# Masked attention of a fused transformer kernel: another order of the steps of a tile on four engines

## The chip, the cores and the metric

The kernel runs on one core of a Trainium2 chip. The metric is the time of the core on the device, in microseconds (us), as the median of several executions. The engines are TensorE (PE; its weight loads are shown apart as PEld), VectorE (DVE), ScalarE (ACT), GpSimd (POOL) and SyncE (SP), which here issues transfers. They run side by side, each through its own queue in order, and wait for one another by semaphores.

## What is computed

Four blocks follow one another on `x` (2 x 2048 rows of 512 values): attention with rotary positions, a quantised feed-forward, the masked attention in which the change lies, and a routed layer of eight experts. The third, cut to what matters:

```python
Q = split_heads(layernorm(x) @ Wq.T + bq)        # 16 heads of 32
K = split_heads(ctx @ Wk.T + bk)                 # 128 keys
V = split_heads(ctx @ Wv.T + bv)
scores = einsum('bhqd,bhkd->bhqk', Q, K) / sqrt(32)
scores = where(mask, 1e-09, scores)
attn = softmax(scores, axis=-1)
x = x + merge_heads(einsum('bhqk,bhkd->bhqd', attn, V)) @ Wo.T + bo
```

## The kernel before

The masked attention goes over 32 tiles of 128 rows, two tiles to a chunk, 16 chunks; the first two, the two in the middle and the last four chunks are written out, the others are loops (`all_chunks`). Each engine has a function `body` with its own list of steps for a tile; these lists, and the semaphores, set the order. A tile's way:

- TensorE makes the 16 heads' scores (`scores`, L2155) into four PSUM banks, `score_ps`, one bank for four heads (128 columns each). There is one such set, so the scores of a tile wait until all exponentials of the tile before have read it (`exped`, raised twice a tile).
- VectorE masks two banks (L1984, a predicated copy in place) and takes their negated row maxima (L1987), then the same for the other two: `find_tops`, which raises `top_ready`.
- ScalarE takes 16 exponentials of 128 columns, head by head, each with its sum (`exponentials`, L1851).
- VectorE inverts the sums by halves of eight heads (`invert`, L1993), and GpSimd multiplies the exponentials of a half by them (`scale`, L1801, raises `scaled`).
- TensorE turns the weights four heads at a time (`turn_probs`, L2202, users PT0 to PT3), ScalarE copies them out of PSUM (`turned_probs`, L1845), TensorE weighs the values (`weigh`, L2218, user W), ScalarE rounds the result to its high part (`attn_high`, L1858), VectorE takes the low part (`attn_low`, L2003), and TensorE makes the output product from three partial products (`output`, L2131 to L2133, user O), which VectorE adds to the rows (`add_out`, L1999).

Beside that a tile brings work for later ones: two of four query projections of the next chunk (`project`, L2131 to L2133, users Qa and Qb, copied out by `queries`, L1841), the normalisation of a row tile (`norm_stats`, `norm_row` on VectorE, `deviation` L1789 and `add_bias` L1795 on GpSimd) and its turning (`turn_x`, L2138, user T) with a high part by ScalarE (`x_high`, L1837) and a low part by VectorE (`x_low`, L1976). In the last chunk a gate product (user L) takes the projections' place.

All those PSUM users other than the scores take turns in four banks, in the order that `plan` gives: a user waits until the one four places ahead of it has been emptied, by the engine that `EMPTIED_BY` names. For a tile the order is Qa, PT2, PT3 (second half of the tile before), O (two tiles before), W (the tile before), Qb, T, PT0, PT1 (first half of this tile), and then the scores of the next tile.

ScalarE's list for a tile is Qa, PT2, PT3, three groups of four exponentials, the weighed values, the fourth group, Qb, x, PT0, PT1. VectorE's is both halves of `find_tops`, `add_out`, first `invert`, `norm_stats`, `attn_low`, statistics of the output row (`row_stats`), `norm_row`, second `invert`, `x_low`.

Of the kernel before, what the change touches and what calls it, by code (L numbers as in the profile page):

```python
# [1607 lines left out]
def masked_and_expert_stage(nc, io, xres, front_offset, ident, seen, masked, router):  # L1608
# [5 lines left out]
    with ExitStack() as stage:  # L1614
# [40 lines left out]

        EMPTIED_BY = {"W": "dve", "Qa": "act", "Qb": "act", "L": "gate", "T": "dve", "O": "dve",
# [6 lines left out]
        def plan(n):  # L1663
# [6 lines left out]
            for t in range(NT if left(n) else NT + 2):  # L1670
# [22 lines left out]
        DVE_STEPS = 4 * NT  # L1693
# [35 lines left out]
        probsT = nc.alloc_sbuf_tensor_at("c_probsT", [P, H1, P], F32, offset=masked.turned_offset)  # L1729
# [6 lines left out]
        HALF = H1 // 2  # L1736

# [11 lines left out]
        with nc.Block() as block:  # L1749
            @block.sync  # L1750
            def _(sp):
                def body(n, j, b, b_before, b_next):
                    if not isinstance(n, int) or n >= 1:

                        sp.wait_ge(top_ready, 2 * NT * (n - 1) + 1)
                    c = n % MASK_CPB
                    sp.dma_start(masks[:, j], io["mask"][bass.ds(c * MASK_CHUNK, MASK_CHUNK), :].rearrange("(t p) k -> p t k", p=P)).then_inc(ld_mask, 16)
# [23 lines left out]
            def _(pool):  # L1781
# [52 lines left out]
            def _(act):  # L1834
# [8 lines left out]
                def turned_probs(full, out, h):  # L1843
                    act.wait_ge(bank_full, full)
                    nc.scalar.copy(probsT[:, QUADS * h:QUADS * h + QUADS, :].rearrange("p h t -> p (h t)"), out[:]).then_inc(freed["act"], 1)  # L1845

                def exponentials(tile, t, h):
                    act.wait_ge(top_ready, 2 * tile + h // 2 + 1)
# [37 lines left out]
                def body(n, j, b, b_before, b_next):  # L1886
                    for t, s in enumerate(plan(n)):
# [5 lines left out]
                        if isinstance(n, int) and tile == 0:  # L1893
                            for h in range(4):
                                exponentials(0, 0, h)
                            for h in (0, 1):
                                turned_probs(here(f"PT{h}").full, here(f"PT{h}").out, h)
# [5 lines left out]
                            continue  # L1903
                        if "Qa" in s:
                            queries(1 - j, 2 * t, here("Qa").full, here("Qa").out)

                        if "PT2" in s:
                            for h in (2, 3):
                                turned_probs(here(f"PT{h}").full, here(f"PT{h}").out, h)
# [12 lines left out]
                        if "PT0" in s:  # L1922
                            for h in (0, 1):
                                turned_probs(here(f"PT{h}").full, here(f"PT{h}").out, h)
# [22 lines left out]
            def _(dve):  # L1947
# [30 lines left out]
                def find_tops(tile, j, t, pair):  # L1978

                    part = score_ps[:, 2 * pair:2 * pair + 2].rearrange("p h g k -> p (h g) k")  # L1980
                    shape = [P, 2 * QUADS, KEYS]
                    dve.wait_ge(score_full, tile + 1)
                    nc.vector.memset(held[:, 1:2], 0.0)
                    ch.step(nc.vector.copy_predicated(part, masks[:, j, t, :].unsqueeze(1).to_broadcast(shape),  # L1984
                                                      tiny[:].unsqueeze(2).to_broadcast(shape)))
                    ch.wait()
                    nc.vector.tensor_reduce(minus_top[:, 2 * pair:2 * pair + 2].rearrange("p h g -> p (h g)"), part, AX.X, ALU.max,  # L1987
                                            negate=True).then_inc(top_ready, 1)

# [45 lines left out]
                def first_step():  # L2035

                    dve.wait_ge(ld_mask, 16)
                    find_tops(0, 0, 0, 0)
                    find_tops(0, 0, 0, 1)
# [8 lines left out]
                    find_tops(1, 0, 1, 0)  # L2048
                    find_tops(1, 0, 1, 1)
# [4 lines left out]
                def body(n, j, b, b_before, b_next):  # L2054
                    if left(n, 2):
                        ch.base, ch.k = n * DVE_STEPS + head, 0
                    for t, s in enumerate(plan(n)):
# [5 lines left out]
                        if isinstance(n, int) and n == LAST and t == NT:  # L2063
                            dve.wait_ge(experts.out_full, 1)
# [8 lines left out]
                        if t < NT and not second:  # L2073
                            if t == 0:
                                dve.wait_ge(ld_mask, 16 * (n + 1))
                            find_tops(tile, j, t, 0)
                            find_tops(tile, j, t, 1)
                        if "O" in s:
                            add_out(use(n, j, t, "O"), tile - 2)
                        if t < NT and not second:  # L2080
                            invert(tile, t, 0)
                        if s["N"]:
                            norm_stats(tile + 2 * NT + 1, (t + 1) % 2)
                        if "W" in s:
                            attn_low(use(n, j, t, "W"), tile - 1)
                        if "O" in s:
                            row_stats(use(n, j, t, "O"), tile - 2)
                        if s["N"]:
                            norm_row(tile + 2 * NT + 1, (t + 1) % 2)
                        if t < NT:  # L2090
                            invert(tile, t, 1)
                        if "T" in s:
# [24 lines left out]
            def _(pe):  # L2117
# [94 lines left out]
                def weigh(u, probs_turned, b):  # L2212
# [3 lines left out]
                    for g in range(QUADS):  # L2216
                        for h in range(4):
                            last = nc.tensor.matmul(out[h * DH1:(h + 1) * DH1, g * P:(g + 1) * P], vals[:, b, 4 * g + h, :], probsT[:, QUADS * h + g, :],  # L2218
# [3 lines left out]
                def body(n, j, b, b_before, b_next):  # L2222

                    for t, s in enumerate(plan(n)):
# [5 lines left out]
                        if isinstance(n, int) and tile == 0:  # L2230
                            pe.wait_ge(scaled, 1)
                            for h in (0, 1):
                                turn_probs(here(f"PT{h}"), t, h)
# [6 lines left out]
                        if "Qa" in s:  # L2240
                            if t == 0:
                                pe.wait_ge(freed["dve"], use(n, j, -1, "T").emptied[1])
                            project(begin(here("Qa")), 1 - j, 2 * t)
                        if isinstance(n, int) and n == LAST and t == NT:
                            pe.wait_ge(exped, 2 * TILES - 1)
                            gate(2, score_bank[0]).then_inc(experts.out_full, 1)
                        if "PT2" in s:
                            pe.wait_ge(scaled, 2 * tile)
                            for h in (2, 3):
                                turn_probs(here(f"PT{h}"), t - 1, h)  # L2250
                        if "O" in s:
                            if isinstance(tile, int) and tile == 2:
                                pe.wait_ge(weight_lo, 2)
                            output(here("O"), use(n, j, t - 1, "W"))
                        if "W" in s:
# [7 lines left out]
                        if "Qb" in s:  # L2263
                            project(begin(here("Qb")), 1 - j, 2 * t + 1)
                        if "L" in s:
                            if t == 0:
                                pe.wait_ge(experts.wg_lo_ready, KB)
                            gate(t, begin(here("L"))[:]).then_inc(bank_full, 1)
                        if "T" in s:
                            turn_x(tile + 2 * NT, t, begin(here("T")))  # L2270
                        if "PT0" in s:
                            pe.wait_ge(scaled, 2 * tile + 1)
                            for h in (0, 1):
                                turn_probs(here(f"PT{h}"), t, h)
# [654 lines left out]
```

## Time and profile before

| | |
|---|---|
| median of 3 runs | 1514.73 us (1512.31 to 1514.99) |
| profiled execution | 1513.22 us, of which the span 1511.4 |
| busy share of the span: PE, DVE, ACT, POOL | 95%, 78%, 58%, 33% |
| masked attention | from about 893 to 1262 us |

The page's shares are averages over four blocks with different limits. The masked attention must be read by itself, in a window of the trace, and there from one tile to the next. Matmuls are pipelined, so the start of one group to the start of the next tells more than a busy time.

### The profile page before, as it was taken

The page shows a single profiled execution, that of the slowest core. Times are in us where ns is not written, and L with a number is a line of the kernel's source. Part 1 is how long each engine was busy: PE and PEld are TensorE (multiplying, and loading weights), DVE is VectorE, ACT ScalarE, POOL GpSimd, SP SyncE. Part 2 cuts the span into 40 slices and gives each one's busy share as a digit, 9 for nine tenths or more (in the row PEclk, how much of TensorE's full clock was granted, in tenths as well). Part 3 has the DMA queues.
Part 4 walks back from the last instruction along what each step waited for, and adds up shares of the span by engine and source line. Part 5 has one row for each costly group of instructions (what it writes and reads, how often), then busy time and mean ns, then how long its engine had stood idle before and what let it go on. Part 6 is the DMA issues. An engine that isn't in the chain of part 4 may idle for free. (4 is left out here: it accounts for less than half of the span.)

```text
span 1511.4 us, 30065 instructions
## 1 busy us (share of the span) xinstructions
PE 1442.1 (95%) x10610; PEld 1076.8 (71%) x10634; DVE 1183.9 (78%) x2421; ACT 878.7 (58%) x2090; POOL 501.7 (33%) x442
## 2 busy tenths in 40 slices
PE   7899999999999999899998998999999999998996
PEld 5677777777777777644443467888888877776885
DVE  6678788887887666788878967888888896786875
ACT  2444444444444443765558747888888876763442
POOL 0122222222222221200004644555555654664333
PEclk9999999999999999999999999999999999999998
DMA  8411111110111101133107610000000024225641
GB/s 300 177 46 45 45 45 45 46 41 15 37 36 45 36 8 77 46 153 154 77 1 282 240 41 3 3 2 2 4 3 3 3 86 174 114 102 180 208 148 58
DMA packets 47807, 118.34 MB, mean 78 GB/s; under 512 B 9422, under 2 KB 15950, under 8 KB 46032
## 3 DMA queue, kind: packets, MB, share of 16 engines
q1 hardware_dynamic: 42016, 100.03, 19.0%
q0 software_dynamic: 5680, 16.85, 2.8%
q8 instruction: 67, 1.10, 0.3%
q14 instruction: 44, 0.36, 0.1%
HBM read 78.90 MB, written 39.80 MB: 79 GB/s over the span
## 5 line engine op out<-in xcount | busy, mean ns | idle before, releaser
L1851 ACT ACTIVATE c_probs<-c_score,c_minus_top 128x128 f32<-128x128 f32 x512 | 183.2, 420 | 4.7 <-DVE c_minus_top L1987 4.6
L1801 POOL TENSOR_TENSOR c_probs<-c_probs,c_recip 128x1024 f32<-128x1024 f32 x64 | 121.6, 1900 | 163.1 <-DVE c_recip L1993 163.1
L700 POOL TENSOR_TENSOR a_attn_lo_parts<-a_attn,a_attn_hi_parts 128x512 fp32r<-128x512 f32 x64 | 80.6, 1294 | 201.4 <-ACT a_attn_hi_parts L762 201.4
L1851 ACT ACTIVATION_READ_ACCUMULATOR c_probs<-c_score,c_minus_top 128x1 f32 x512 | 133.3, 260 | 0.0
L758 ACT COPY a_attn<-a_pv_ps 128x512 f32<-128x512 f32 x64 | 36.6, 572 | 148.5 <-PE a_pv_ps L1064 148.5
L1478 POOL TENSOR_TENSOR xres<-xres,b_delta 128x512 f32<-128x512 f32 x24 | 48.3, 2027 | 210.6 <-DVE b_delta L1535 210.6
L430 PE MATMUL a_bank<-a_x_hi_parts,a_wq_hi 128*128 128x256 f32 x512 | 107.0, 291 | 0.3 <-PEq L445 0.3
L430 PE MATMUL a_bank<-a_x_lo_parts,a_wq_hi 128*128 128x256 f32 x512 | 103.0, 283 | 0.0
L696 POOL TENSOR_TENSOR a_x_lo_parts<-a_x_full,a_x_hi_parts 128x512 fp32r<-128x512 f32 x30 | 38.0, 1289 | 195.4 <-ACT a_x_hi_parts L733 195.4
L430 PE MATMUL a_bank<-a_x_hi_parts,a_wq_lo 128*128 128x256 f32 x512 | 102.8, 282 | 0.0
L1032 PE MATMUL a_bank<-a_wo_hi,a_attn_hi_parts 128*128 128x512 f32 x248 | 99.4, 401 | 0.0
L727 ACT ACTIVATE a_x_full<-a_bank,a_shift,a_gain 128x256 f32<-128x256 f32 x60 | 30.2, 555 | 116.9 <-PE a_bank L422 116.9
L1034 PE MATMUL a_bank<-a_wo_hi,a_attn_lo_parts 128*128 128x512 f32 x248 | 98.1, 396 | 0.0
L1033 PE MATMUL a_bank<-a_wo_lo,a_attn_hi_parts 128*128 128x512 f32 x248 | 98.0, 395 | 0.0
L2516 ACT CAST d_xT_hi<-c_score 128x512 fp32r<-128x512 f32 x67 | 39.3, 586 | 99.1 <-PE c_score L2759 92.6
L1306 ACT ACTIVATE b_silu<-b_gate,ahead_scale 128x512 f32<-128x512 f32 x88 | 60.2, 684 | 56.5 <-PE b_gate L1400 55.8
L742 ACT ACTIVATE a_probs<-a_score_ps 128x1024 f32<-128x1024 f32 x64 | 65.7, 1026 | 44.2 <-PE a_score_ps L1049 44.2
L1400 PE MATMUL b_gate<-b_xT,ahead_gateT 128*128 128x512 bf16 x339 | 87.4, 379 | 3.2 <-ACT b_xT L1283 2.7
L1341 DVE SCALAR_TENSOR_TENSOR b_hidden<-b_up,ahead_scale,b_silu 128x512 f32<-128x512 f32 x88 | 65.7, 747 | 30.7 <-PE b_up L1400 27.4
L1400 PE MATMUL b_up<-b_xT,ahead_upT 128*128 128x512 bf16 x340 | 88.9, 379 | 0.4
L430 PEld LDWEIGHTS a_bank<-a_x_hi_parts,a_wq_hi 128*128 128x128 f32 x512 | 78.9, 190 | 13.7 <-issue 6.3
L1984 DVE COPY_PREDICATED_SCALAR c_score<-c_masks,c_tiny 128x1024 f32 x64 | 82.1, 1283 | 5.2 <-issue 5.2
(358 smaller groups left out, 4304.8 us busy)
## 6 DMA issues: line engine op xcount, KB each, us to landing
hidden<-b_hidden SPq DMA_DIRECT2D x5, 2816.0 KB, 8.1
b_hidden<-hidden SPq DMA_DIRECT2D x5, 2816.0 KB, 10.6
xres<-in_x SPq DMA_DIRECT2D x8, 1024.0 KB, 14.2
d_we<-in_we SPq DMA_DIRECT2D x8, 1024.0 KB, 7.2
xres<-in_w_gate_up SPq DMA_DIRECT2D x7, 1024.0 KB, 5.4
d_got<-rows SPq DMA_DIRECT2D x20, 258.0 KB, 2.9
xres<-rows SPq DMA_DIRECT2D x19, 258.0 KB, 2.9
a_rot<-in_rot SPq DMA_DIRECT2D x16, 256.0 KB, 3.1
```

The source lines that it names most:

```text
L430: last = nc.tensor.matmul(out[:, i, :], w[:, k, cols], x[:, k, :], start=(j == 0 and i == 0), stop=(j == len(products) - 1 and i == 1))
L700: nc.gpsimd.tensor_tensor(of_spread(attn_lo, g), of_spread(attn, g), of_spread(attn_hi, g), ALU.subtract).then_inc(attn_lo_ready, 1)
L742: nc.scalar.activation(buf, score_ps[:, p % 2], ACT.Tanh, scale=1.0 / (DH0 ** 0.5 * GROK)).then_inc(capped, 1)
L1032: nc.tensor.matmul(out, hi, w_hi, start=first, stop=False)
L1033: nc.tensor.matmul(out, hi, w_lo, start=False, stop=False)
L1034: return nc.tensor.matmul(out, lo, w_hi, start=False, stop=last)
L1306: nc.scalar.activation(silu[:, u % RING, :], gate_ps[:, u % RING, :], ACT.Silu, scale=gate_scale[:, i:i + 1]).then_inc(silu_ready, 1)
L1341: nc.vector.scalar_tensor_tensor(hidden[:, n % KEPT, i, :], up_ps[:, u % RING, :], up_scale[:, i:i + 1], silu[:, u % RING, :], ALU.mult, A ...
L1400: last = nc.tensor.matmul(ps[:, u % RING, :], w[:, k, i * P:(i + 1) * P], xT[:, n % 2, k, :], start=(k == 0), stop=(k == KB - 1))
L1801: nc.gpsimd.tensor_tensor(part, part, recip[:, t % 2, heads].unsqueeze(2).to_broadcast([P, HALF, KEYS]), ALU.mult).then_inc(scaled, 1)
L1851: last = nc.scalar.activation(probs[:, t, at, :], score_ps[:, h, g, :], ACT.Exp, bias=minus_top[:, h, g:g + 1], accum_out=total[:, t, at:a ...
L1984: ch.step(nc.vector.copy_predicated(part, masks[:, j, t, :].unsqueeze(1).to_broadcast(shape), tiny[:].unsqueeze(2).to_broadcast(shape)))
```

## The change

- Masks and maxima come in three pieces (`PIECES`): bank 0, bank 1, and banks 2 and 3 together. `top_ready` is raised three times a tile. `find_tops` is split into `mask_scores` and `take_tops`.
- VectorE's list becomes: first piece; `attn_low` of the weighed values that TensorE made at the end of the step before; second piece; mask of the third; first `invert`; maximum of the third; `norm_stats`, `add_out`, `norm_row`, `row_stats`, second `invert`, `x_low`.
- ScalarE's list becomes: first group of exponentials; Qa; second group; PT2, PT3; Qb; third and fourth group; x; weighed values; PT0, PT1.
- TensorE's order, and that of the banks, becomes Qa, PT2, PT3, Qb, O, T, PT0, PT1, W, then the scores of the next tile. In the last chunk it is T, PT2, PT3, O, L, PT0, PT1, W.
- GpSimd scales the first half in two pieces of four heads (`SCALED`), each raising `scaled`; TensorE waits for each ahead of its own group of transposes.
- The turned weights get a second buffer, used by tiles in turn. It lies where `wo` was loaded, so ScalarE waits once, in the second tile, until its low part has been made.

The diff, cut to its core:

```diff
+        PIECES = [slice(0, 1), slice(1, 2), slice(2, 4)]
+        TOPS = len(PIECES)
...
-                for what in ("PT0", "PT1", "Qa", "Qb", "T") if g == 0 else ("Qa", "PT2", "PT3", "O", "W", "Qb", "L", "T", "PT0", "PT1"):
+                order = ("Qa", "PT2", "PT3", "Qb", "O", "T", "PT0", "PT1", "W") if left(n) else ("T", "PT2", "PT3", "O", "L", "PT0", "PT1", "W")
+                for what in ("PT0", "PT1", "Qa", "Qb", "T") if g == 0 else order:
...
+        SCALED = [QUADS, HALF]
+        SCALES = sum(HALF // width for width in SCALED)
...
-                        sp.wait_ge(top_ready, 2 * NT * (n - 1) + 1)
+                        sp.wait_ge(top_ready, TOPS * NT * (n - 1) + 1)
...
                 def scale(tile, t, half):
                     pool.wait_ge(recip_ready, 2 * tile + half + 1)
-                    heads = slice(half * HALF, (half + 1) * HALF)
-                    part = probs[:, t % 2, heads, :]
-                    nc.gpsimd.tensor_tensor(part, part, recip[:, t % 2, heads].unsqueeze(2).to_broadcast([P, HALF, KEYS]),
-                                            ALU.mult).then_inc(scaled, 1)
+                    for at in range(half * HALF, (half + 1) * HALF, SCALED[half]):
+                        heads = slice(at, at + SCALED[half])
+                        part = probs[:, t % 2, heads, :]
+                        nc.gpsimd.tensor_tensor(part, part, recip[:, t % 2, heads].unsqueeze(2).to_broadcast([P, SCALED[half], KEYS]),
+                                                ALU.mult).then_inc(scaled, 1)
...
                 def exponentials(tile, t, h):
-                    act.wait_ge(top_ready, 2 * tile + h // 2 + 1)
+                    act.wait_ge(top_ready, TOPS * tile + min(h, TOPS - 1) + 1)
...
+                        if t < NT and not second:
+                            exponentials(tile, t, 0)
                         if "Qa" in s:
                             queries(1 - j, 2 * t, here("Qa").full, here("Qa").out)
-
+                        if "T" in s and not left(n):
+                            x_high(tile + 2 * NT, j, t, here("T").full, here("T").out)
+                        if t < NT and not second:
+                            exponentials(tile, t, 1)
                         if "PT2" in s:
                             for h in (2, 3):
-                                turned_probs(here(f"PT{h}").full, here(f"PT{h}").out, h)
+                                turned_probs(here(f"PT{h}").full, here(f"PT{h}").out, t - 1, h)
+                        if "Qb" in s:
+                            queries(1 - j, 2 * t + 1, here("Qb").full, here("Qb").out)
                         if t < NT:
-                            for h in range(2 if isinstance(n, int) and tile == 1 else 0, 3):
-                                exponentials(tile, t, h)
+                            exponentials(tile, t, 2)
+                            exponentials(tile, t, 3)
+                        if "T" in s and left(n):
+                            x_high(tile + 2 * NT, j, t, here("T").full, here("T").out)
                         if "W" in s:
                             attn_high(here("W"))
-                        if t < NT:
-                            exponentials(tile, t, 3)
-                        if "Qb" in s:
-                            queries(1 - j, 2 * t + 1, here("Qb").full, here("Qb").out)
-                        if "T" in s:
-                            x_high(tile + 2 * NT, j, t, here("T").full, here("T").out)
...
-                        if t < NT and not second:
+                        if not second:
                             if t == 0:
                                 dve.wait_ge(ld_mask, 16 * (n + 1))
                             find_tops(tile, j, t, 0)
+                            attn_low(use(n, j, t - 1, "W"), tile - 2)
                             find_tops(tile, j, t, 1)
+                            if not left(n):
+                                x_low(tile + 2 * NT, j, t, use(n, j, t, "T").out)
+                            mask_scores(tile, j, t, 2)
+                            invert(tile, t, 0)
+                            take_tops(2)
+                        if s["N"]:
+                            norm_stats(tile + 2 * NT + 1, (t + 1) % 2)
                         if "O" in s:
                             add_out(use(n, j, t, "O"), tile - 2)
...
+                        if "Qb" in s:
+                            project(begin(here("Qb")), 1 - j, 2 * t + 1)
                         if "O" in s:
...
                             output(here("O"), use(n, j, t - 1, "W"))
...
+                        if "T" in s and left(n):
+                            turn_x(tile + 2 * NT, t, begin(here("T")))
+                        if "PT0" in s:
+                            for h in (0, 1):
+                                pe.wait_ge(scaled, SCALES * tile + h + 1)
+                                turn_probs(here(f"PT{h}"), t, h)
                         if "W" in s:
...
-                            weigh(here("W"), here("PT3"), b if t >= 1 else b_before)
+                            weigh(here("W"), here("PT3"), t - 1, b if t >= 1 else b_before)
```

## Rows read from the trace of the kernel before

**Rows 1.** Busy time by stretch: stretch, length, busy us and instructions per engine, PEclk, DMA
```profile
951.00:1220.00 269.00, 264.44 (x3009) 226.18 (x3004) 230.98 (x451) 234.87 (x1000) 141.13 (x103) 1.00 0.02 3
```

**Rows 2.** Waits, 951 to 1220 us: us in total, times, longest
```profile
ACT c_q L1841 <- PE c_bank L2133: 34.8, 25, 2.6
...
PEld c_score L2155 <- ACT c_probs L1851: 4.7, 17, 0.5
```

**Rows 3.** Chain that ended last, 1046 to 1071 us: start, us, what
```profile
1055.40 0.48 ACT c_attn_hi_parts L1858
...
1057.69 1.17 PE c_score L2155 x32
```

**Rows 4.** DVE in order of time: start, us, engine, line, operation
```profile
951.20 1.28 DVE L1984 COPY_PREDICATED_SCALAR c_score<-c_masks,c_tiny 128x1024 f32 x1 [1.31 <-issue]
...
1054.03 0.20 DVE L1993 RECIPROCAL c_recip<-c_total 128x8 f32<-128x8 f32 x1
1054.15 0.64 DVE L1958 BATCH_NORM_STATS2 c_stats<-xres 128x6 f32<-128x512 f32 x1
...
1059.04 1.29 DVE L1984 COPY_PREDICATED_SCALAR c_score<-c_masks,c_tiny 128x1024 f32 x1
1060.37 1.22 DVE L1987 TENSOR_REDUCE c_minus_top<-c_score 128x8 f32<-128x1024 f32 x1
1061.52 1.28 DVE L1984 COPY_PREDICATED_SCALAR c_score<-c_masks,c_tiny 128x1024 f32 x1
...
1219.96 1.28 DVE L1984 COPY_PREDICATED_SCALAR c_score<-c_masks,c_tiny 128x1024 f32 x1
```

**Rows 5.** ACT in order of time, one tile
```profile
1050.13 1.07 ACT L1845 COPY c_probsT<-c_bank 128x512 f32<-128x512 f32 x2
1051.09 0.38 ACT L1851 ACTIVATE c_probs<-c_score,c_minus_top 128x128 f32<-128x128 f32 x1
...
1053.84 0.42 ACT L1851 ACTIVATE c_probs<-c_score,c_minus_top 128x128 f32<-128x128 f32 x1
...
1055.20 0.67 ACT L1858 CAST c_attn_hi_parts<-c_bank 128x512 fp32r<-128x512 f32 x1
1055.67 0.47 ACT L1851 ACTIVATE c_probs<-c_score,c_minus_top 128x128 f32<-128x128 f32 x1
...
1057.05 0.60 ACT L1841 ACTIVATE c_q<-c_bank,c_q_bias 128x256 f32<-128x256 f32 x1
```

**Rows 6.** PE in order of time, one tile
```profile
1057.69 1.17 PE L2155 MATMUL c_score<-c_keys,c_q 32*128 32x128 f32 x32 [0.34 <-ACT c_q L1841]
...
1064.18 1.08 PE L2218 MATMUL c_bank<-c_probsT,c_vals 128*32 128x128 f32 x32
1065.19 0.39 PE L2131 MATMUL c_bank<-c_x_hi_parts,c_wq_hi 128*128 128x256 f32 x1
...
1068.26 1.17 PE L2155 MATMUL c_score<-c_keys,c_q 32*128 32x128 f32 x32
```

**Rows 7.** DVE groups over the span: count, busy us, mean ns, idle before
```profile
L1326 DVE TENSOR_REDUCE b_h_peak<-b_hidden 128x1 f32<-128x512 f32 x88 | 59.3, 675 | 0.0
L886 DVE TENSOR_REDUCE a_row_scale<-xres 128x3 f32<-128x1536 f32 x6 | 10.5, 1743 | 0.0
...
L2003 DVE TENSOR_TENSOR c_attn_lo_parts<-c_bank,c_attn_hi_parts 128x512 fp32r<-128x512 f32 x32 | 22.1, 691 | 22.9 <-ACT c_attn_hi_parts L1858 22.9
```

**Rows 8.** POOL: one half scaled, in order of time; two groups over the span
```profile
1054.32 1.90 POOL L1801 TENSOR_TENSOR c_probs<-c_probs,c_recip 128x1024 f32<-128x1024 f32 x1 [3.83 <-DVE c_recip L1993]
...
L2461 POOL TENSOR_TENSOR d_we_lo<-d_we,d_we_hi 128x512 fp32r<-128x512 f32 x32 | 40.6, 1289 | 35.0 <-ACT d_we_hi L2528 23.5 <-DVE d_onehot L2606 11.5
...
L2453 POOL TENSOR_TENSOR d_held<-d_held 128x1 f32<-128x1 f32 x47 | 8.8, 188 | 62.2 <-DVE d_y L2714 55.9 <-DVE d_slot_u L2617 6.2
```

**Rows 9.** PE in order of time, tile 3
```profile
947.32 1.90 PE L2202 MATMUL c_bank<-ident,c_probs 128*128 128x128 f32 x8 [1.84 <-POOL c_probs L1801]
```

More of the change, by code:

```diff
@@ L1728, in masked_and_expert_stage @@
         probs = nc.alloc_sbuf_tensor_at("c_probs", [P, 2, H1, KEYS], F32, offset=masked.offset)
-        probsT = nc.alloc_sbuf_tensor_at("c_probsT", [P, H1, P], F32, offset=masked.turned_offset)
+        probsT = [nc.alloc_sbuf_tensor_at(f"c_probsT{t}", [P, H1, P], F32, offset=offset)
+                  for t, offset in enumerate((masked.turned_offset, front_offset + 4 * TPC * ROW))]
         attn_hi, attn_lo = (sb("attn_" + x, [P, KB, P], F32R) for x in ("hi_parts", "lo_parts"))
@@ L1896, in body @@
                             for h in (0, 1):
-                                turned_probs(here(f"PT{h}").full, here(f"PT{h}").out, h)
+                                turned_probs(here(f"PT{h}").full, here(f"PT{h}").out, t, h)
                             queries(1 - j, 2 * t, here("Qa").full, here("Qa").out)
@@ L1976, in x_low, with mask_scores @@
                     nc.vector.tensor_tensor(x_lo[at], turned[:].rearrange("p (k c) -> p k c", k=KB), x_hi[at], ALU.subtract).then_inc(freed["dve"], 1)
[L1978 to L1982, printed above, removed]
+                def mask_scores(tile, j, t, i):
+                    part = score_ps[:, PIECES[i]].rearrange("p h g k -> p (h g) k")
+                    shape = [P, part.shape[1], KEYS]
+                    if i == 0:
+                        dve.wait_ge(score_full, tile + 1)
                     nc.vector.memset(held[:, 1:2], 0.0)
@@ L2037, in first_step @@
                     dve.wait_ge(ld_mask, 16)
-                    find_tops(0, 0, 0, 0)
-                    find_tops(0, 0, 0, 1)
+                    for i in range(TOPS):
+                        find_tops(0, 0, 0, i)
                     for tile in range(NT):
@@ L2047, in first_step @@
                     invert(0, 0, 1)
-                    find_tops(1, 0, 1, 0)
-                    find_tops(1, 0, 1, 1)
+                    for i in range(TOPS):
+                        find_tops(1, 0, 1, i)
                     norm_row(2 * NT + 1, 1)
@@ L2076, in body @@
                             find_tops(tile, j, t, 0)
+                            attn_low(use(n, j, t - 1, "W"), tile - 2)
                             find_tops(tile, j, t, 1)
+                            if not left(n):
[5 more added lines that the diff above has]
+                            norm_stats(tile + 2 * NT + 1, (t + 1) % 2)
                         if "O" in s:
                             add_out(use(n, j, t, "O"), tile - 2)
-                        if t < NT and not second:
-                            invert(tile, t, 0)
                         if s["N"]:
-                            norm_stats(tile + 2 * NT + 1, (t + 1) % 2)
-                        if "W" in s:
-                            attn_low(use(n, j, t, "W"), tile - 1)
+                            norm_row(tile + 2 * NT + 1, (t + 1) % 2)
                         if "O" in s:
                             row_stats(use(n, j, t, "O"), tile - 2)
[L2088 to L2092, printed above, removed]
+                        invert(tile, t, 1)
+                        if left(n):
                             x_low(tile + 2 * NT, j, t, use(n, j, t, "T").out)
@@ L2217, in weigh @@
                         for h in range(4):
-                            last = nc.tensor.matmul(out[h * DH1:(h + 1) * DH1, g * P:(g + 1) * P], vals[:, b, 4 * g + h, :], probsT[:, QUADS * h + g, :],
+                            last = nc.tensor.matmul(out[h * DH1:(h + 1) * DH1, g * P:(g + 1) * P], vals[:, b, 4 * g + h, :], probsT[t % 2][:, QUADS * h + g, :],
                                                     start=True, stop=True)
@@ L2243, in body @@
                             project(begin(here("Qa")), 1 - j, 2 * t)
+                        if "T" in s and not left(n):
+                            turn_x(tile + 2 * NT, t, begin(here("T")))
                         if isinstance(n, int) and n == LAST and t == NT:
@@ L2254, in body @@
                             output(here("O"), use(n, j, t - 1, "W"))
+                        if "L" in s:
+                            if t == 0:
+                                pe.wait_ge(experts.wg_lo_ready, KB)
+                            gate(t, begin(here("L"))[:]).then_inc(bank_full, 1)
+                        if "T" in s and left(n):
+                            turn_x(tile + 2 * NT, t, begin(here("T")))
+                        if "PT0" in s:
+                            for h in (0, 1):
+                                pe.wait_ge(scaled, SCALES * tile + h + 1)
+                                turn_probs(here(f"PT{h}"), t, h)
                         if "W" in s:
@@ L2262, in body @@
                             gate(3, score_bank[1]).then_inc(experts.out_full, 1)
[L2263 to L2274, printed above, removed]
                         if t < NT - 1:
```

25 lines of the change are left out of this document (16 added, 9 removed).

## The prediction

> **What bounds the kernel now.** I read the busy times by stretch first. Between 951 and 1220 us the masked attention is in its regular beat, and all three large engines are busy 86 to 98% of the time at a granted clock of 1.00 [rows 1]. No engine is free by a wide margin, yet none is simply full: such a stretch is set by a loop of hand-overs. The list of waits shows one: the scores (L2155) wait for the exponentials, while ScalarE's 34.8 us of waiting for projections, over 25 tiles, lie in front of the exponentials' own release [rows 2]. The chain that ended last goes through the exponentials, the copy of the weighed values that stands among them, and the scores [rows 3].
>
> The period is read on VectorE: the first mask of tile 4 starts at 951.20, that of tile 29 at 1219.96, so 268.76 us for 25 tiles, 10.75 each [rows 4]. One turn adds up as follows [rows 4 to 6]. Mask and maximum of the first half take 1059.04 to 1061.52, 2.48. ScalarE is then still in two copies of turned weights (begun at 1050.13 one tile earlier), so the exponentials start at 1051.09, some 0.3 after the maximum is there. Twelve exponentials take 4.11 (1051.09 to 1055.20), the copy of the weighed values 0.47, the last four 1.38, to 1057.05. The scores start 0.64 later, with a query copy in between (0.28 where there is none), and the next mask 1.35 after them (1057.69 to 1059.04). Sum 10.4 to 10.8. PE's own list is 10.2 of that (1057.69 to 1068.26, less 0.3 of waits), so it has little slack, and DVE (231 us in 25 tiles, 9.2 each) and ACT (9.4) have little more.
>
> **The change, part by part.** I lay the new turn out from the start of the first mask, t = 0, in the order in which each engine now has its work.
>
> *Single banks.* A mask and a maximum over 512 columns are new shapes. For 1024 columns they take 1.28 and 1.22 [rows 4]. Half of that, 0.64 and 0.61, is the lower bound. For the upper one: a reduction of 1536 columns takes 1743 ns and one of 512 takes 675 ns, so 512 columns are worth 0.53 [rows 7]; taking that off leaves 0.75 for the mask and 0.69 for the maximum. I take these, since the 675 ns row lies beside them. Per tile DVE gets some 0.4 more work.
>
> A rule that speaks against the split is in the Trainium skill, VectorE: DVE Perf Modes, section "The TRN2 errata": each instruction pays a fixed cost, 120 cycles in its table where it reads PSUM, about 151 in what it measured. The 1224 ns row is 1175 cycles at that page's 0.96 GHz, 151 more than its 1024 columns, so the trace agrees with the larger. By 120 cycles each new shape would be an estimated 0.66 and the turn below 0.24 shorter.
>
> *VectorE and ScalarE.* Mask 0.75, 0.04 to the maximum (1059.04 + 1.29 to 1060.37), maximum 0.69: there at 1.48. An operation behind a maximum starts 0.07 before that one's end (1060.37 + 1.22 against 1061.52), so the subtraction for the weighed values, 0.69 [rows 7], runs 1.41 to 2.10; the second mask starts at 2.03 and the second maximum is there at 3.51. ScalarE takes four exponentials from 1.52, for 1.37, and the query copy (0.47 at most) to 3.36: hidden, because the second bank comes only now. Exponentials again 3.55 to 4.92. Then the two copies of turned weights (0.96) and the other query copy: to 6.3. Meanwhile DVE has masked the upper half (3.44 to 4.73), but *the reciprocal now stands ahead of its maximum* and waits for the exponentials: it starts 0.19 after them (1053.84 against 1054.03), at 5.11; the maximum follows 0.12 later (1054.03 to 1054.15), at 5.23, and is there at 6.45. So the copies are hidden by 0.15, and DVE sets the third release. Exponentials 6.49 to 9.23, scores 9.51, next mask 10.86.
>
> *What leaves the path:* 1.0 by which the first maximum comes earlier, 0.3 of copies ahead of the exponentials, the 0.47 copy among them, and the query copy ahead of every second scores. *What comes onto it:* 0.6 until the second bank is there, 1.5 between the second group of exponentials and the third. They nearly cancel: 10.86 against 10.75.
>
> *PE's new order* must fit below that. It starts on the projection at -0.14, once the residual part of x is there (x copy 0.7 on ScalarE and 0.7 on DVE after 9.23, so 10.7). Its list without the scores (1.1) and the weighing (1.0, 1064.18 to 1065.19) is 8.1, which ends with the second turned group at 8.0 if nothing holds it. GpSimd could: the half takes 1.90 for 1024 columns, an operation on two single columns 188 ns, 512 columns of two whole operands 1.29 [rows 8]. A piece is 1.05 between the first two, with bounds 0.95 (half of 1.90) and 1.29. It starts 0.29 after the reciprocal does (1054.03 against 1054.32), at 5.40, so the pieces are there at 6.45 and 7.45, both in time. Weighing needs the output product's bank, which DVE has emptied by 8.05 (third maximum, statistics 1.0, addition 0.7). PE reaches the scores at 9.1, 0.4 before the exponentials are done. Covered; with 1.29 a piece by 0.06. Without that cover all that is over 0.4 is paid in every tile.
>
> *Moved at no cost:* deviation and row bias on GpSimd stand behind the pieces, with some 0.3 and 1 us left before their readers. The copies of x and of the weighed values, and two of turned weights, go into the 3.2 us between the last exponentials and the next first maximum, and fill 2.1 of it. The wait that SP's mask transfer has counts three maxima a tile in place of two; nobody waits for that transfer. The second buffer of turned weights costs no instruction.
>
> *The ends.* In the first tiles PE once waits 1.84 us for GpSimd and then runs eight transposes in 1.90, at the lower clock level [rows 9]. The first piece shortens such a wait by some 0.7; the new wait of the second projection for the subtraction lengthens another by as much. The last two tiles have the gate in DVE's queue in either order. I put both ends at nothing, plus or minus 1.5 us.
>
> **Sum.** 25 x (10.86 - 10.75) = +2.7 us. The profiled execution is 1513.22 us with a span of 1511.4; the median of the runs is 1514.73, 1.5 above it. I add to the median: 1517.4. What a measurement can tell from no change is about 0.2%, 3.0 us, so this is no change, by a little.
>
> **The rivals.**
> A, the forecast: the turn is 10.7 to 11.0, time 1514 to 1521. For it: every term but the two new shapes was read where that same hand-over decided. Chance 0.55.
>
> B, faster: the new shapes cost half of the old ones. Then the first two maxima are there at 1.29 and 3.13, the third at 6.1, and the turn is 10.5, where PE's list with its waits ends too: 25 x -0.25 = -6.3, time 1508.5. Against it is the 675 ns row. Chance 0.18.
> With the Trainium skill's 120 cycles, named above, the turn would be 10.62: -3.3, time 1511.4. Chance 0.06, as the 1224 ns row is against it.
>
> C, slower: GpSimd becomes the bound. The second group's transposes wait for the second piece, and weighing, 1.0 us, now stands between them and the scores. It decides from 0.4 us of delay, or 1.3 us for a piece. If a piece took 1.6, midway from 1.29 to the 1.90 of the whole half, the second would be there at 8.55, PE at the scores at 10.05 instead of 9.51: 25 x 0.54 = +13.5 on top of A, time 1531. For it: a piece pays its fixed part twice. Against: the 512-column row. Chance 0.16, half of it for a slip of half this size, 1524.
>
> The rest, 0.05, is spread over both sides.
>
> **How the numbers follow.** Faster by over 0.2%: B 0.17, the 120 cycles 0.04, A 0.04, rest 0.02: 0.27. Within: A 0.30, the others 0.04: 0.34. Slower: A 0.21, C 0.16, rest 0.02: 0.39. The range goes down to B with the ends' 1.5 us, 1507, and up to the cheaper half of C, 1524.
>
> **What would show it.** Right: 10.8 to 10.9 us from one tile's first mask to the next; a 512-column mask near 0.75 and maximum near 0.69; the first exponentials 1.5 after the mask; a wait of ScalarE for the third maximum and of DVE's reciprocal for the exponentials; a short wait of PE for VectorE's addition ahead of weighing, and then for the exponentials. Wrong: shapes at 0.64 and 0.61 (B); PE at the scores after the exponentials have ended, having waited for the second piece (C); a granted clock below 1.00 in the regular stretch.

## The result and the profile after

The changed kernel takes 1508.14 us (median of 15 runs) against 1512.06 for the kernel before on the same chip: a ratio of 0.9973, 95% interval 0.9964 to 0.9981, or some 4.1 us less. Run once more beside the later experiments it gave 0.9970 (0.9959 to 0.9980). Its profiled execution has a span of 1505.8 us, 5.6 below that of before. The forecast was 2.7 us more.

Busy time by stretch, the same stretch as [rows 1]:

```profile
951.00:1220.00 269.00, 263.22 (x3019) 229.22 (x3018) 240.91 (x530) 240.67 (x1012) 145.69 (x127) 1.00 0.02 3
```

The granted clock is 1.00 and PE is full to 98%, both as before; VectorE has gained work (240.9 us after 231.0), with some 0.2 of a tile more of the stage in the same window. The list of waits of that stretch (us in total, times, longest) answers to [rows 2]:

```profile
ACT c_probs L1858 <- DVE c_minus_top L2003: 25.3, 26, 1.1
DVE c_recip L2013 <- ACT c_probs L1858: 9.5, 28, 0.4
...
PEld c_score L2177 <- ACT c_probs L1858: 5.8, 17, 0.4
PEld c_bank L2153 <- DVE c_x_lo_parts L1988: 5.2, 24, 0.3
...
PEld c_bank L2240 <- DVE xres L2019: 3.1, 8, 0.6
```

ScalarE's 34.8 us of waiting for projections are gone. In their place stand other waits. Three are those that the prediction named: the reciprocal for the exponentials, PE for the exponentials and (eight times, in tiles 4 to 11) for VectorE's addition ahead of weighing. The fourth, ScalarE for a maximum, is another than the one named: nearly all of the 25.3 us lies ahead of the first group of exponentials, while the third group starts with no idle time behind ScalarE's copies. Runs 8 and 9 show that the third maximum holds it all the same. One turn, that of tile 14, on VectorE in order of time (answers to [rows 4]):

```profile
1055.57 0.75 DVE L1997 COPY_PREDICATED_SCALAR c_score<-c_masks,c_tiny 128x512 f32 x1
1056.36 0.69 DVE L2003 TENSOR_REDUCE c_minus_top<-c_score 128x4 f32<-128x512 f32 x1
1056.96 0.68 DVE L2023 TENSOR_TENSOR c_attn_lo_parts<-c_bank,c_attn_hi_parts 128x512 fp32r<-128x512 f32 x1
1057.57 0.75 DVE L1997 COPY_PREDICATED_SCALAR c_score<-c_masks,c_tiny 128x512 f32 x1
...
1058.36 0.69 DVE L2003 TENSOR_REDUCE c_minus_top<-c_score 128x4 f32<-128x512 f32 x1
1058.97 1.28 DVE L1997 COPY_PREDICATED_SCALAR c_score<-c_masks,c_tiny 128x1024 f32 x1
...
1060.62 0.20 DVE L2013 RECIPROCAL c_recip<-c_total 128x8 f32<-128x8 f32 x1 [0.36 <-ACT c_probs L1858]
1060.73 1.18 DVE L2003 TENSOR_REDUCE c_minus_top<-c_score 128x8 f32<-128x1024 f32 x1
...
1066.15 0.75 DVE L1997 COPY_PREDICATED_SCALAR c_score<-c_masks,c_tiny 128x512 f32 x1
```

ScalarE in the same turn (answers to [rows 5]):

```profile
1057.09 0.37 ACT L1858 ACTIVATE c_probs<-c_score,c_minus_top 128x128 f32<-128x128 f32 x1 [1.06 <-DVE c_minus_top L2003]
...
1059.08 0.37 ACT L1858 ACTIVATE c_probs<-c_score,c_minus_top 128x128 f32<-128x128 f32 x1
...
1060.46 1.08 ACT L1852 COPY c_probsT<-c_bank 128x512 f32<-128x512 f32 x2
1061.41 0.52 ACT L1848 ACTIVATE c_q<-c_bank,c_q_bias 128x256 f32<-128x256 f32 x1
1061.94 0.37 ACT L1858 ACTIVATE c_probs<-c_score,c_minus_top 128x128 f32<-128x128 f32 x1
...
1064.69 0.62 ACT L1844 CAST c_x_hi_parts<-c_bank 128x512 fp32r<-128x512 f32 x1
```

From the first mask on: exponentials at 1.52, second group 3.51, reciprocal 5.05, third group 6.37, the last ends at 9.12 (an end is read here, as in the prediction, at the start of ScalarE's next operation). That is the predicted turn (1.52, 3.55, 5.11, 6.49, 9.23), the first point as predicted and the others 0.04 to 0.12 earlier. PE in the same turn (answers to [rows 6]):

```profile
1054.23 1.17 PE L2177 MATMUL c_score<-c_keys,c_q 32*128 32x128 f32 x32 [0.23 <-ACT c_probs L1858]
...
1063.68 1.08 PE L2240 MATMUL c_bank<-c_probsT,c_vals 128*32 128x128 f32 x32
1064.90 1.17 PE L2177 MATMUL c_score<-c_keys,c_q 32*128 32x128 f32 x32
```

The scores at 1054.23 lead to the mask at 1055.57, 1.34 later. Those at 1064.90 lead to one at 1066.15, 1.25 later. GpSimd's two pieces, 5.33 us after the mask (answers to [rows 8]):

```profile
1060.90 2.04 POOL L1808 TENSOR_TENSOR c_probs<-c_probs,c_recip 128x512 f32<-128x512 f32 x2 [3.35 <-DVE c_recip L2013]
```

The chain that ended last shows the loop and its places (start, us, what):

```profile
1051.18 2.91 ACT c_probs L1858 x16
1054.10 0.14 issue
1054.23 1.21 PE c_score L2177 x32
...
1055.62 0.71 DVE c_score L1997
1056.33 0.02 issue
1056.36 0.69 DVE c_minus_top L2003
1057.05 0.59 DVE c_attn_lo_parts L2023
```

Where the time went is read from the first masks of the tiles (L1997 here, L1984 before), of which these are tiles 4 and 29 on VectorE:

```profile
949.15 0.75 DVE L1997 COPY_PREDICATED_SCALAR c_score<-c_masks,c_tiny 128x512 f32 x1 [1.05 <-issue]
...
1216.08 0.75 DVE L1997 COPY_PREDICATED_SCALAR c_score<-c_masks,c_tiny 128x512 f32 x1
```

Tiles 4 to 29 take 266.93 us in place of 268.76, 10.68 a tile (-1.83). From tile 29's first mask to the end of the span it is 289.72 in place of 291.44 (-1.72). Between the first masks of tiles 0 and 4 it is 50.81 in place of 49.84 (+0.97). The remaining 3.0 of the 5.6 us arose ahead of the stage, in code that is the same: first mask at 898.34 against 901.36, and 898 to 903 in all the profiles below. So the pair of profiles overstates the gain; the runs' 4.1 us is the figure.

### The profile page after: what moved, and what is told of

Its sections match the earlier page's. It is cut to its first block and busy times, and to the rows that moved or that the text cites. A ratio compares the mean times of both kernels' runs of the same rounds, so it can differ in the third digit from the quotient of the medians.

```text
span 1505.8 us, 30244 instructions
## 1 busy us (share of the span) xinstructions
PE 1436.9 (95%) x10610; PEld 1077.7 (72%) x10634; DVE 1195.9 (79%) x2517; ACT 883.0 (59%) x2090; POOL 507.5 (34%) x474
## 5 line engine op out<-in xcount | busy, mean ns | idle before, releaser
L1808 POOL TENSOR_TENSOR c_probs<-c_probs,c_recip 128x512 f32<-128x512 f32 (+1 forms) x96 | 126.1, 1328 | 154.5 <-DVE c_recip L2013 154.5
L1858 ACT ACTIVATION_READ_ACCUMULATOR c_probs<-c_score,c_minus_top 128x1 f32 x512 | 107.8, 210 | 0.0
L1997 DVE COPY_PREDICATED_SCALAR c_score<-c_masks,c_tiny 128x512 f32 (+1 forms) x96 | 89.1, 928 | 5.5 <-issue 4.2
```

Source lines behind the costliest of these rows:

```text
L1858: last = nc.scalar.activation(probs[:, t, at, :], score_ps[:, h, g, :], ACT.Exp, bias=minus_top[:, h, g:g + 1], accum_out=total[:, t, at:a ...
```

## The experiments

This table stands for all of them; "turn" is the mean from tile 4 to tile 29, "to the end" runs from tile 29's first mask and so holds the last two turns as well.

| kernel | median, us | ratio to before (95%) | turn, us | to the end, us |
|---|---|---|---|---|
| before | 1510.96 to 1513.58 | 1 | 10.75 | 291.4 |
| changed | 1508.14 | 0.9973 (0.9964 to 0.9981) | 10.68 | 289.7 |
| 1 reciprocal behind third maximum | 1520.66 | 1.0054 (1.0033 to 1.0075) | 11.13 | 291.4 |
| 2 first half scaled in one piece | 1508.25 | 0.9966 (0.9954 to 0.9978) | 10.68 | 289.7 |
| 3 addition ahead of statistics | 1523.68 | 1.0073 (1.0057 to 1.0089) | 11.14 | 291.3 |
| 4 subtraction behind second maximum | 1536.49 | 1.0155 (1.0137 to 1.0173) | 11.55 | 295.5 |
| 5 two halves | 1534.42 | 1.0144 (1.0127 to 1.0161) | 11.50 | 293.7 |
| 6 before, with single banks only | 1512.69 | 0.9994 (0.9980 to 1.0008) | 10.78 | 291.4 |
| 7 copies ahead of exponentials | 1530.30 | 1.0115 (1.0097 to 1.0132) | 11.61 | 289.9 |
| 8 fourth maximum around the reciprocal | 1505.55 | 0.9953 (0.9936 to 0.9971) | 10.62 | 289.4 |
| 9 both behind the reciprocal | 1502.35 | 0.9941 (0.9927 to 0.9955) | 10.58 | 288.1 |
| 10 changed, once more | 1505.94 | 0.9970 (0.9959 to 0.9980) | 10.69 | 290.2 |

**1. The first reciprocal behind the third maximum.**

```diff
                             mask_scores(tile, j, t, 2)
-                            invert(tile, t, 0)
                             take_tops(2)
+                            invert(tile, t, 0)
```

> The first reciprocal goes behind the third maximum. Theory (a tile's beat is the hand-over loop of scores, first maximum, exponentials; GpSimd's pieces and PE's list are covered by some 0.5 us): the third maximum comes at 6.0 instead of 6.37 after the mask, but ScalarE's copies hold the exponentials until 6.3 anyway; the reciprocal comes 0.9 later, so GpSimd's second piece ends at 8.4 instead of 7.5, PE turns until 8.8, weighs until 9.9 and the scores come 0.5 us late in each of some 28 tiles: +14, about 1522 us. Rival (GpSimd's pieces have room of 1 us and more, and the wait of the reciprocal is on the path): 0.06 to 0.3 us less a tile, 1500 to 1506 us.

As the theory: 11.13 a tile, 0.45 more. GpSimd's pieces of this run in order of time:

```profile
1070.25 2.04 POOL L1808 TENSOR_TENSOR c_probs<-c_probs,c_recip 128x512 f32<-128x512 f32 x2 [4.12 <-DVE c_recip L2013]
```

PE of this run behind them:

```profile
1071.34 0.66 PE L2224 MATMUL c_bank<-ident,c_probs 128*128 128x128 f32 x4 [0.17 <-POOL c_probs L1808]
1072.34 0.66 PE L2224 MATMUL c_bank<-ident,c_probs 128*128 128x128 f32 x4 [0.34 <-POOL c_probs L1808]
1072.92 1.08 PE L2240 MATMUL c_bank<-c_probsT,c_vals 128*32 128x128 f32 x32
1073.94 1.17 PE L2177 MATMUL c_score<-c_keys,c_q 32*128 32x128 f32 x32
```

The pieces start 6.14 us after the mask (1064.11), 0.81 later than the changed kernel's 1060.90 - 1055.57 = 5.33; both groups of transposes wait for GpSimd, and weighing and scores follow with no gap. Of 0.81 us 0.45 is paid, so the room was 0.36: the prediction's "0.4 us before the exponentials are done".

**2. GpSimd's half in one piece.** `SCALED = [HALF, HALF]`, and PE waits once for both groups.

> GpSimd scales the first half in one piece of eight heads again, all else as in the changed kernel. Theory: the piece of 1.9 us from 5.4 ends at 7.3, PE's transposes of both groups then follow at once and end at 8.1, where weighing waits for VectorE's addition in any case: no change, 1507 to 1510 us, with a longer wait of PE ahead of the first group. Rival (the two pieces carry the gain, since PE is at its limit): 0.3 us a tile more, 1516 us.

No change, as the theory: PE now waits for the piece ahead of the first group (L2224, PEld, 17 times, 7.1 us from 951 to 1220), and the turn stays. The two pieces carry nothing.

**3. VectorE's addition ahead of the statistics.** It was meant to take away PE's wait ahead of weighing.

```diff
-                        if s["N"]:
-                            norm_stats(tile + 2 * NT + 1, (t + 1) % 2)
                         if "O" in s:
                             add_out(use(n, j, t, "O"), tile - 2)
                         if s["N"]:
+                            norm_stats(tile + 2 * NT + 1, (t + 1) % 2)
                             norm_row(tile + 2 * NT + 1, (t + 1) % 2)
```

> VectorE's addition of the output product goes ahead of the row statistics, so that weighing finds its bank free 0.7 us earlier. Theory (the exponentials release the scores, PE is merely there in time): PE then waits for the exponentials where it waited for the addition, and the turn stays at 10.6 to 10.8 us: 1507 to 1510 us. Rival (PE's gapless list is the bound and its wait for the addition is paid): 0.15 to 0.35 us less a tile, 1499 to 1504 us.

Neither: 0.46 a tile more. VectorE of this run in order of time:

```profile
1058.06 1.17 DVE L2003 TENSOR_REDUCE c_minus_top<-c_score 128x8 f32<-128x1024 f32 x1
1059.85 0.69 DVE L2019 TENSOR_TENSOR xres<-c_bank,xres 128x512 f32<-128x512 f32 x1 [0.61 <-PE c_bank L2154]
1060.45 0.69 DVE L1970 BATCH_NORM_STATS2 c_stats<-xres 128x6 f32<-128x512 f32 x1
...
1062.21 0.55 DVE L1982 TENSOR_SCALAR c_xn<-xres,c_mv,c_rstd 128x512 f32<-128x512 f32 x1 [0.67 <-POOL c_rstd L1795]
...
1063.38 0.64 DVE L1988 TENSOR_TENSOR c_x_lo_parts<-c_bank,c_x_hi_parts 128x512 fp32r<-128x512 f32 x1
1063.94 0.75 DVE L1997 COPY_PREDICATED_SCALAR c_score<-c_masks,c_tiny 128x512 f32 x1
```

VectorE now stands 0.61 us before an output product that isn't done, and 0.67 before GpSimd's deviation, which the addition had covered. Its list runs late to the residual part of x, the mask stands right behind that, and PE waits some 0.7 a turn for the same subtraction ahead of the next projection (17.5 us in 25 times from 951 to 1220). So from third maximum to next mask VectorE's list is itself within some 0.3 us of the beat (it waits 0.27 for the copy of x in the changed kernel), which neither theory had in it.

**4. The subtraction behind the second maximum.**

```diff
                             find_tops(tile, j, t, 0)
-                            attn_low(use(n, j, t - 1, "W"), tile - 2)
                             find_tops(tile, j, t, 1)
+                            attn_low(use(n, j, t - 1, "W"), tile - 2)
```

> VectorE's subtraction for the weighed values goes behind the second bank's maximum, out of the way of the second group of exponentials. Theory: these gain 0.15 us, but the bank of PE's second projection comes free at 3.6 instead of 2.15 us, PE's list grows by 1.4, of which its waits for GpSimd and for the addition absorb 0.8: 0.6 us more a tile, about 1525 us. Rival (PE has the room, the second maximum is on the path): 0.15 us less a tile, 1504 us.

Direction and mechanism as the theory, size more: 0.87 a tile. Two of its waits (us in total, times, longest) over 1054 to 1200 us:

```profile
PEld c_bank L2153 <- DVE c_attn_lo_parts L2023: 18.3, 13, 1.5
PE c_bank L2153 <- DVE c_attn_lo_parts L2023: 15.2, 13, 1.2
```

The second projection starts 3.54 us after the mask instead of 2.15. Of these 1.39 us 0.52 is absorbed, not the 0.8 that the expectation took.

**5. Two halves.** `PIECES = [slice(0, 2), slice(2, 4)]`, the second group of exponentials waiting for the first half.

> The changed kernel with masks and maxima by two halves of two banks again; the reciprocal still stands between the mask and the maximum of the second half. Theory (the beat is the hand-over loop, and the single banks pay for the copies between the exponentials): first maximum at 2.5 instead of 1.5 us, two groups and a query copy to 5.7, reciprocal 5.9, second maximum 7.2, exponentials to 9.9, scores 10.2, next mask 11.4: 0.75 us more a tile, about 1530 us. Rival (the gain comes from the other parts, PE sets the beat): 1508 to 1512 us.

0.82 a tile more, as the theory. The reciprocal of this run, the mask being at 1064.66, comes at 5.87 in place of 5.05:

```profile
1070.53 0.20 DVE L2013 RECIPROCAL c_recip<-c_total 128x8 f32<-128x8 f32 x1 [1.52 <-ACT c_probs L1858]
```

**6. Single banks alone, in the kernel before.** `find_tops` in three pieces, nothing else.

> The kernel before with only the single banks: masks and maxima in three pieces, every other order as before. Theory: ScalarE's copies of turned weights hold the first exponentials until 2.8 us in any case and the later maxima come before their groups, so nothing is gained, and VectorE has 0.4 us more work a tile: 0 to 0.2 us more a tile, 1512 to 1518 us, and the time from the last tile's first mask to the end as in the kernel before (268.3 us). Rival (single banks alone carry the gain): 1507 to 1509 us.

No change, 10.78 a tile. ScalarE of this run in order of time, the mask being at 1048.02:

```profile
1049.86 1.07 ACT L1847 COPY c_probsT<-c_bank 128x512 f32<-128x512 f32 x2
1050.82 0.38 ACT L1853 ACTIVATE c_probs<-c_score,c_minus_top 128x128 f32<-128x128 f32 x1
```

The exponentials follow the copies with no wait, 2.80 us after the mask as in the kernel before, although the first maximum is there at 1.5.

**7. The copies ahead of the first two groups again**, in the changed kernel:

```diff
-                            exponentials(tile, t, 0)
                         if "Qa" in s:
                             queries(1 - j, 2 * t, here("Qa").full, here("Qa").out)
...
-                            exponentials(tile, t, 1)
                         if "PT2" in s:
                             for h in (2, 3):
                                 turned_probs(here(f"PT{h}").full, here(f"PT{h}").out, t - 1, h)
+                            exponentials(tile, t, 0)
+                            exponentials(tile, t, 1)
```

> The changed kernel with the copies of the query projection and of the turned weights ahead of the first two groups of exponentials, as in the kernel before. Theory: the turned weights are there at 2.2 us after the mask, so the first exponentials start at 2.8 instead of 1.5, the second group ends at 5.6 instead of 4.9, reciprocal and third maximum follow: 7.1, exponentials to 9.8, next mask 11.35: 0.65 us more a tile, about 1526 us. Rival (ScalarE has the room, PE sets the beat): 1508 us.

0.93 a tile more; the first exponentials start 2.97 us after the mask in tile 14 and 3.09 in tile 13 (expected 2.8). They are 1.45 later than in the changed kernel, the reciprocal behind them 0.88 (mask at 1063.68):

```profile
1069.61 0.20 DVE L2012 RECIPROCAL c_recip<-c_total 128x8 f32<-128x8 f32 x1 [1.24 <-ACT c_probs L1858]
```

So single banks and copies between exponentials each need the other: alone the first gives nothing (6), and the changed kernel loses 0.82 without the first (5) and 0.93 without the second (7), which makes it slower than the kernel before. No run changed TensorE's order or the second buffer of turned weights by itself, so what these carry is not shown.

**8. The third maximum in two single banks, the reciprocal between them.**

```diff
-        TOPS = len(PIECES)
+        TOPS = 4
...
+                            take_tops(2)
                             invert(tile, t, 0)
-                            take_tops(2)
+                            take_tops(3)
```

> The third maximum in two single banks, one ahead of the first reciprocal and one behind it, each with its own release of ScalarE. Theory: ScalarE's three copies hold the third group until 6.3 us, 0.06 before the present start, and the reciprocal comes 0.3 later, which PE's and GpSimd's room covers: no change, 1506 to 1510 us. Rival (the third maximum holds the exponentials): 0.35 us less a tile, about 1499 us.

A little more than the theory's: 0.06 a tile less. ScalarE now works through from the second group to the last, and the third group starts at 6.21 in place of 6.38 (means of tiles 4 to 28; the theory took 6.3). So in the changed kernel the third maximum held it by some 0.17, and the copies were hidden, as the prediction had it with 0.15. Most of that gain is lost again: the reciprocal comes at 5.33, and PE waits 0.15 to 0.20 for GpSimd's second piece.

**9. Both of them behind the reciprocal**, which so comes at 5.05 again:

> The third maximum in two single banks as in the run before, but both behind the first reciprocal, which so comes at 5.05 us again. Theory (ScalarE's copies hold the third group until 6.2, and GpSimd's second piece holds PE's list where the reciprocal comes later): the third maximum is there at 5.9, the fourth at 6.5, well ahead of its group; the second piece ends at 7.4 instead of 7.6 us and PE reaches the scores before the exponentials end: turn 10.5 to 10.55, 1502 to 1505.5 us. Rival (PE's list of 10.6 is the bound): no change against the run before, 1505 to 1507 us.

VectorE of this run in order of time, the mask being at 1057.16:

```profile
1062.21 0.20 DVE L2015 RECIPROCAL c_recip<-c_total 128x8 f32<-128x8 f32 x1 [0.36 <-ACT c_probs L1858]
1062.33 1.24 DVE L2003 TENSOR_REDUCE c_minus_top<-c_score 128x4 f32<-128x512 f32 x2
```

ScalarE of this run, its third group:

```profile
1063.37 0.40 ACT L1858 ACTIVATE c_probs<-c_score,c_minus_top 128x128 f32<-128x128 f32 x1
```

The third group starts at 6.21 again, and the turn is 10.58, close to the theory's 10.5 to 10.55. This is the lowest time: 0.9941 of the kernel before, an interval that lies below the changed kernel's. It overlaps that of run 8, so between these two only the turns speak, 10.58 against 10.62.

**10. The changed kernel again.**

> The changed kernel once more, unaltered, beside the run above on the same chip. Both theories: 0.996 to 0.998 of the kernel before, 10.68 us a tile between tiles 4 and 29, and 266.6 us from the last tile's first mask to the end (268.2 in the two kernels with the order of before in the last chunk). If the end is scatter, it lies nearer to 268.

The turn is 10.69, and the stretch to the end 290.2, nearer to the changed kernel's 289.7 than to the 291.4 of the two kernels with the old order in the last chunk (before and run 6). From tile 31's first mask it is 265.9, still less than the 266.6 expected. Busy time by stretch at the end, in the kernel before (PEclk is third from the end of the line):

```profile
1240.00:1250.00 10.00, 7.60 (x75) 6.21 (x76) 8.31 (x16) 7.22 (x31) 7.48 (x5) 0.83 0.29 107
```

The same stretch in the changed kernel:

```profile
1240.00:1250.00 10.00, 9.85 (x80) 8.26 (x81) 8.21 (x17) 8.25 (x39) 8.03 (x7) 1.00 0.30 102
```

Before, PE waits 2.40 us ahead of the last tile's turned weights (at 1244.17) and then runs them and half of an output product at the lower clock level. In the changed kernel the turning of x fills the gap, the wait is 1.38 (at 1240.15), and the clock stays at 1.00. In run 10 the wait is 1.26, the granted clock fell to 0.92 in the 22 us about tile 31, and the end is 0.5 longer: the wait is 1.25 to 1.47 in all ten profiles with the new order, and the granted clock there is 1.00 in six of them. From tile 31's first mask to the end nine of these ten take 265.3 to 267.0, run 4 takes 269.3, and the two kernels with the old order take 268.2 and 268.3. No run changed the last chunk alone, so the cause of the end's gain is not shown.

## Why the prediction was wrong, point by point

- *What bounds the kernel*: held. Runs 1, 4, 5 and 7 each delay one hand-over of the loop and pay what exceeds 0.36 and 0.52 us where the delay falls on PE (1 and 4), and all of it where it falls on the exponentials: in 5 and 7 the reciprocal comes 0.82 and 0.88 later, and the turn grows by 0.82 and 0.93.
- *New shapes*: held, as the groups of VectorE's instructions in the stage show (count, busy us, mean ns, idle before):

```profile
L1997 DVE COPY_PREDICATED_SCALAR c_score<-c_masks,c_tiny 128x512 f32 x64 | 48.0, 751 | 5.5 <-issue 4.2
L2003 DVE TENSOR_REDUCE c_minus_top<-c_score 128x4 f32<-128x512 f32 x64 | 44.3, 692 | 2.2
```

  They were put at 0.75 and 0.69. Rival B, with 0.64 and 0.61, falls, and so does that of the 120 cycles. The measured 1508.14 lies beside B's 1508.5, but by chance, as B's shapes did not come. The 692 ns are an estimated 664 cycles at the clock of the Trainium skill's page VectorE: DVE Perf Modes, 152 over the 512 columns, which agrees with the larger figure of its section "The TRN2 errata".
- *GpSimd's pieces*: held, 2.04 for two. Rival C falls; run 1 measures its room at 0.36 against 0.4.
- *The third release*: held. VectorE sets it, 0.17 behind the copies by runs 8 and 9, against the predicted 0.15.
- *PE covered, weighing held by the addition until 8.05*: held from tile 12 on (8.11). In tiles 4 to 11 the addition ends later and weighing starts at 8.24 to 8.29, still just in time; in tile 5 it starts at 8.49, and that turn is 10.75 in place of 10.61.
- *The failed step* is the end of the turn: "Exponentials 6.49 to 9.23, scores 9.51, next mask 10.86", and from it the sum's "10.86 - 10.75". Its path is the right one, its terms were mis-sized. From tile 4 to tile 29 they are, as means: third group at 6.38 in place of 6.49, its exponentials 2.75 in place of 2.74, from there to the scores 0.24 in place of 0.28, and from the scores to the next mask 1.31 in place of 1.35. So 0.11 of the 0.18 us a tile comes from the third group: in tile 14 the second group started 0.04 early, the reciprocal came 0.16 behind that group's end and not 0.19, and the third maximum took 1.18 and not 1.22. The other 0.07 is the hand-over, which had been read about tile 14: it is 0.21 and 1.25 in tiles 6 to 10 (a turn of 10.61: 6.40 + 2.75 + 0.21 + 1.25), and in turn 0.21 and 1.25 or 0.29 and 1.34 in tiles 12 to 23 (10.58 and 10.76). The trace of the kernel before shows the same: scores to mask 1.24 to 1.26 into tiles 5 to 11, and 1.35 or 1.43 to 1.44 in turn into tiles 13 to 24, where 0.28 and 1.44 stand in one tile and 0.64 and 1.35 in the next. All together 25 x 0.18 = 4.5 us, which turns +2.7 into -1.8.
- The kernel before has such stretches as well: its mean of 10.75 is 10.81 in tiles 5 to 11 and 10.71 in tiles 13 to 24. The change gains 0.18 a tile in the former and 0.04 in the latter.
- *The ends* failed too, by less: they were put at 0, plus or minus 1.5 us. The last chunk gave 1.7 (1.2 in run 10), for a cause that is not shown, the first tiles nothing that can be told from scatter (49.8 and 49.7 with the old order; 50.8, 50.2 and 47.3 with the new).

Beat and end make -1.8 and -1.7, -3.5 together, inside the runs' interval of 2.9 to 5.4 us less. The forecast's time of 1517.4 also stood on three runs of the kernel before, 1514.73, where 15 gave 1512.06. That the sum was two nearly equal numbers, each over 10 us, meant that errors of 0.1 in single hand-overs decided the sign.

## What to carry to other kernels

Where two orders differ by 1% of a turn, read each hand-over in every stretch of the trace and in even and odd tiles before multiplying it by the number of tiles; one tile's 0.1 us is the whole answer. Splitting an operation for an earlier release pays only together with a consumer that is free to take it (runs 5, 6 and 7), and what looks like an idle reorder may be the cover of two waits (run 3). When three engines lie within 0.5 us of the beat, look for the release that can come earlier without moving anything else: run 9 found as much again in one maximum.

## What was not expected of the hardware

- The same hand-over, scores to first mask, takes 1.25 us in tiles 5 to 11 of the changed kernel and alternates between 1.25 and 1.34 in tiles 13 to 24, with the same instructions; in tiles 25 to 28, where GpSimd also prepares gate weights, it is 1.39 to 1.49. In the kernel before it is 1.49 or 1.85 into tiles 25 to 28. The reason was not tested.
- A multiplication on GpSimd costs little more in two pieces: 2 x 1043 - 1897 = 189 ns, which is what an operation on single columns takes there (188 ns, [rows 8]).
